# A four-layer graph network: the leftover rows of the first edge pass, gathered and copied in two halves

### What is the reference?

```python
q_exp = jnp.broadcast_to(query_embedding, (n, HIDDEN))
nq = jnp.concatenate([node_features, q_exp], axis=-1)
q = (nq @ Wq + bq).reshape(n, HEADS, HEAD_DIM)
k = (nq @ Wk + bk).reshape(n, HEADS, HEAD_DIM)
v = (node_features @ Wv + bv).reshape(n, HEADS, HEAD_DIM)
rel_bias = relation_embeddings[edge_type].reshape(-1, HEADS, HEAD_DIM)
scores = jnp.sum(q[dst] * (k[src] + rel_bias), axis=-1) / SCALE
seg_max = jnp.maximum(jax.ops.segment_max(scores, dst, num_segments=n), 0.0)
exp_s = jnp.exp(scores - seg_max[dst])
seg_sum = jax.ops.segment_sum(exp_s, dst, num_segments=n)
attn = exp_s / (seg_sum[dst] + 1e-08)
out = jax.ops.segment_sum(attn[:, :, None] * v[src], dst, num_segments=n)
return out.reshape(n, HIDDEN) @ Wo + bo
```

### What does the change do?

The buffer is handled as columns 0 to 1 and columns 2 to 3. Each half has its own count of landed gathers and its own word that it is free; GpSimd copies the indices of a half and gathers it once that half is free, and SyncE's queue copies each half after its gathers, the first half once `rows_r` is free, the second after the first has landed. `rows_r` is told ready once, after both, and VectorE's turn is as it was.

```diff
 # copy_overflow, SyncE's queue
                         with sp.Fori(0, turns) as i:
-                            sp.wait_ge(s("got_r_l0"), (t0 + i) * (32 * MORE) + 32 * MORE)
-                            sp.wait_ge(s("rows_r_free"), 1)
-                            sp.sem_inc(s("rows_r_free"), -1)
-                            sp.dma_start(rows_r, land_r).then_inc(s("moved"), 16)
-                            sp.wait_ge(s("moved"), 16)
-                            sp.sem_inc(s("moved"), -16)
-                            sp.sem_inc(s("land_r_free"), 1)
+                            for c in range(0, MORE, PAIR):
+                                sp.wait_ge(s(f"got_r_l0_{c}"), (t0 + i) * (32 * PAIR) + 32 * PAIR)
+                                if c == 0:
+                                    sp.wait_ge(s("rows_r_free"), 1)
+                                    sp.sem_inc(s("rows_r_free"), -1)
+                                sp.dma_start(rows_r[:, c:c + PAIR], land_r[:, c:c + PAIR]).then_inc(s("moved"), 16)
+                                sp.wait_ge(s("moved"), 16)
+                                sp.sem_inc(s("moved"), -16)
+                                sp.sem_inc(s(f"land_r_free{c}"), 1)
                             sp.sem_inc(s("rows_r_in"), 1)
 # gathers, GpSimd
                             with pool.Fori(0, turns) as i:
-                                pool.wait_ge(s("land_r_free"), 1)
-                                pool.sem_inc(s("land_r_free"), -1)
-                                pool.tensor_copy(idx_r[:], run_now[:].rearrange("p (k s) -> p k s", k=2)[:, :, bass.ds(i * MORE + FIRST, MORE)]).then_inc(ch.semaphore, ch.one())
-                                copied()
-                                for c in range(MORE):
-                                    pool.indirect_dma_start(land_r[:, c, 0:W0], None, source,
-                                                            bass.IndirectOffsetOnAxis(ap=idx_r[:, 0, c:c + 1].bitcast(U32), axis=0)).then_inc(s("got_r_l0"), 16)
-                                    pool.indirect_dma_start(land_r[:, c, W0:WL], None, rel_d,
-                                                            bass.IndirectOffsetOnAxis(ap=idx_r[:, 1, c:c + 1].bitcast(U32), axis=0)).then_inc(s("got_r_l0"), 16)
+                                for c in range(0, MORE, PAIR):
+                                    pool.wait_ge(s(f"land_r_free{c}"), 1)
+                                    pool.sem_inc(s(f"land_r_free{c}"), -1)
+                                    pool.tensor_copy(idx_r[:, :, c:c + PAIR], run_now[:].rearrange("p (k s) -> p k s", k=2)[:, :, bass.ds(i * MORE + FIRST + c, PAIR)]).then_inc(ch.semaphore, ch.one())
+                                    copied()
+                                    for n in range(c, c + PAIR):
+                                        pool.indirect_dma_start(land_r[:, n, 0:W0], None, source,
+                                                                bass.IndirectOffsetOnAxis(ap=idx_r[:, 0, n:n + 1].bitcast(U32), axis=0)).then_inc(s(f"got_r_l0_{c}"), 16)
+                                        pool.indirect_dma_start(land_r[:, n, W0:WL], None, rel_d,
+                                                                bass.IndirectOffsetOnAxis(ap=idx_r[:, 1, n:n + 1].bitcast(U32), axis=0)).then_inc(s(f"got_r_l0_{c}"), 16)
```

More of the change, by code:

```diff
@@ L2438, in _ @@
                     split_table()
-                    for name in ["land_r_free", "rows_r_free"]:
+                    for name in ["land_r_free0", f"land_r_free{PAIR}", "rows_r_free"]:
                         dve.sem_inc(s(name), 1)
@@ L2445, in _ @@
                     finish()
-                    for name, n in [("agg_free", 1), ("land_r_free", 1), ("rows_r_free", 1), ("land_a_free", 2)]:
+                    for name, n in [("agg_free", 1), ("land_r_free0", 1), (f"land_r_free{PAIR}", 1), ("rows_r_free", 1), ("land_a_free", 2)]:
                         dve.wait_ge(s(name), n)
```

### What does the profiler show before the change?

One profiled execution on the slowest core, in us unless ns is written; L12 is line 12 of the kernel. 1 busy time (PEld: TensorE's weight loads), 2 busy tenths in 40 slices (PEclk: granted clock), 3 DMA queues, 4 the chain that ended last, 5 costly groups with the idle time before them and its releaser, 6 DMA issues. The chain is left out here.

```text
span 7315.9 us, 113854 instructions
## 1 busy us (share of the span) xinstructions
PE 2846.8 (39%) x28649; PEld 2360.2 (32%) x28650; DVE 4583.9 (63%) x10704; ACT 1481.6 (20%) x3863; POOL 3743.2 (51%) x4525
## 2 busy tenths in 40 slices
PE   4269933366777423443234433454300000002344
PEld 3248813355666323433234422344200000000122
DVE  9757545577888456775668756677544555554334
ACT  0123301111222212222122223344311111110000
POOL 0055414555444355554555545554467776664666
PEclk9999956677888666776667766666655555555677
DMA  0024304445455333344333443334332222232345
GB/s 23 10 71 108 101 23 131 123 129 135 120 120 123 78 75 79 84 83 73 80 80 81 86 71 72 72 75 76 53 51 59 57 57 56 54 57 63 76 99 92
DMA packets 311708, 576.70 MB, mean 79 GB/s; under 512 B 139230, under 2 KB 215499, under 8 KB 291539
## 3 DMA queue, kind: packets, MB, share of 16 engines
q0 software_dynamic: 113232, 255.82, 22.1%
q1 hardware_dynamic: 160354, 278.19, 12.4%
q10 hardware_dynamic: 38049, 41.86, 1.9%
HBM read 479.10 MB, written 29.32 MB: 69 GB/s over the span
## 5 line engine op out<-in xcount | busy, mean ns | idle before, releaser
L3057 PE MATMUL bank<-tab,oh 128*128 128x136 bf16 x11700 | 923.7, 253 | 638.6 <-PEq L3049 545.0
L3057 PEld LDWEIGHTS bank<-tab,oh 128*128 128x128 bf16 x11700 | 894.5, 114 | 698.5 <-issue 698.5
L1423 PE MATMUL bank<-ident,hid 128*128 128x128 f32 x125 | 55.8, 446 | 2438.1 <-PEq L1422 2422.0
L1423 PEld LDWEIGHTS bank<-ident,hid 128*128 128x128 f32 x125 | 22.7, 182 | 2484.8 <-issue 2484.8
L2794 POOL DMA_INDIRECT land_a<-table,idx_a x624 | 653.1, 1047 | 228.2 <-issue 166.4
L2814 POOL DMA_INDIRECT land_r<-table,idx_r x492 | 537.4, 1092 | 283.8 <-POOLq L2784 192.5
L2980 ACT ACTIVATE rows<-bank 128x408 f32<-128x408 f32 x936 | 399.2, 515 | 770.5 <-ACTq L2979 767.0
L2905 DVE TENSOR_TENSOR prod<-prod 128x128 f32<-128x128 f32 (+4 forms) x621 | 537.1, 865 | 14.5
L2891 DVE TENSOR_TENSOR prod<-rows,bank 128x5376 f32<-128x5376 f32 x75 | 431.6, 5754 | 52.6 <-DVEq L2890 52.6
L3316 PE MATMUL bank<-tab_l,oh_l 128*128 128x384 bf16 x1250 | 263.2, 381 | 385.8 <-PEq L3310 354.8
L2603 PE MATMUL bank<-tab_l,oh_l 128*128 128x128 bf16 x3846 | 358.5, 232 | 125.1 <-PEq L2566 121.8
(11 more groups left out here) (512 smaller groups left out, 8232.4 us busy)
## 6 DMA issues: line engine op xcount, KB each, us to landing
loc<-el_loc SPq DMA_DIRECT2D x78, 1088.0 KB, 5.7
loc_l<-el_loc SPq DMA_DIRECT2D x52, 1088.0 KB, 6.6
typ_l<-el_typ SPq DMA_DIRECT2D x52, 672.0 KB
rows_r<-land_r SPq DMA_DIRECT2D x246, 136.0 KB
landings_l<-landings_l SPq DMA_DIRECT2D x41, 784.0 KB
attr<-in_edge_attr ACTq DMA_DIRECT2D x75, 343.8 KB
land_a<-table,idx_a POOLq DMA_INDIRECT x936, 2.5
land_r<-table,idx_r POOLq DMA_INDIRECT x492, 3.7
```

The source lines that it names most:

```text
L3057: last = pe.matmul(got[g % full][:, (c - of[0]) * W1:(c - of[0] + 1) * W1], oh[:, o], tab[:, t, x], start=n == 0, stop=n == len(parts) - 1 ...
```

### How long did it take before?

| what | before |
|---|---|
| time, median of 3 runs | 7306.48 us (7304.84 to 7309.16) |
| the profiled execution: its time, its span | 7317.68 us, 7315.9 us |
| first edge pass, from its first gathers of leftovers to its last block | about 1140 to 2460 us of the span |
| busy in that stretch | VectorE 994.94 us, TensorE 806.39 us, GpSimd 629.46 us of 1320.00 |
| granted clock in that stretch | 0.78 |
| a copy of `land_r`, first edge pass | 41 of 784.0 KB |
| a copy of a half of `land_r`, second layer | 246 of 136.0 KB |

### What was predicted before the run?

VectorE was taken to bound the first edge pass, the change acting on its wait for `rows_r`. Second turns +8.4, third turns -2.8, fourth and fifth turns -9.6 gave about -4 us: 7302.5 us, range 7291 to 7315 us.

### Faster or slower?

Run time stayed within half a per cent, down by 0.32%.

With the change the kernel takes 7286.10 us (median of 9 runs, 7275.13 to 7289.38), the kernel before 7304.98 us beside it (9 runs, 7302.91 to 7318.07). The ratio is 0.9968, 95% interval 0.9957 to 0.9978: 18.9 us faster, where 4 us and no change that counts had been forecast. The profiled execution took 7283.59 us.

A forecast was written before the change was run, and what follows sets the result against it.

The forecast's parts named there:

- VectorE bounds the first edge pass: First edge pass: VectorE sets its length, and the change acts where VectorE waits for `rows_r`; no size of its own.
- the blocks with one turn of leftovers don't move: Fifteen one-turn blocks of the first edge pass: the copy lands long before VectorE comes to it, so nothing moves.
- the second turns lose: Six two-turn blocks: two serial half copies of 3.1 us each against about 4.1 whole; 1.4 us lost each, +8.4 us.
- third turns gain 0.7 us each: Third turns in four blocks: 21.0 us in halves against about 4.1 + 17.6 us, 0.7 us gained each, -2.8 us.
- the fourth and fifth turns of the first block gain 9 to 10 us together: First block's last two turns: gathers and copies overlap fully, 12.5 and 13.5 us a turn for 17.7, -9.6 us.
- the sum is -4 us: Whole kernel: +8.4 - 2.8 - 9.6, about -4 us, to 7302.5 us; within 0.2% had chance 0.75.
- The strongest way to slower: Copy time nearly all fixed: two-turn blocks lose 3.4 us each, third turns 1.3; about 7324 us; slower by over 0.2%: 0.13.

### Why was the prediction wrong?

**That VectorE bounds the first edge pass, and that the change acts on its wait for the copied rows: right.** This wait fell from 131.1 to 123.9 us, and the second layer began 7.4 us earlier, at 2479.29 instead of 2486.73 us.

**That the blocks with one turn of leftovers don't move: right.** Their waits stayed at 0.34 us.

**That the second turns lose, because two half copies go one after the other once VectorE has freed the destination: right, the size somewhat high.** 1.4 us was forecast for each of six two-turn blocks, 8.4 in all; their waits, 4.12 us in one and 4.93 to 5.00 us in five, became 5.86 to 5.91 us, 6.4 us more in all. A half of 392 KB took 2.8 us and not the estimated 3.1. With the wait between the two copies taken out, the second turns waited 4.2 to 4.7 us, which shows that the order of the two copies is what they paid for. From a copy's issue to the queue's next load of a list, a whole copy of 784 KB took 4.26 us and a half 3.18: halving took 1.1 us off, and by these two about 2.1 us (an estimate, the step to the next load included) stays whatever the size. The Trainium skill (DMA: Bandwidth & Descriptors, Anatomy of one DMA) gives a DMA that GpSimd issues a fixed part of about 2.0 us that size doesn't change; these copies are issued by SyncE, and the trace shows a fixed part of about that size for them.

**That third turns gain 0.7 us each, the second turn in front of them counted in: too small.** In the three blocks of three turns the waits of the second and third turn together fell by 1.4, 2.2 and 1.0 us; in the first block they rose by 0.3 us. That is 4.2 us gained in the four blocks, for 2.8 forecast.

**That the fourth and fifth turns of the first block gain 9 to 10 us together: right.** Their waits fell from 12.40 and 12.51 to 6.63 and 8.88 us, 9.4 us. With both halves freed together, the same turns wait 12.2 us again and the first pass is as long as before (1355.5 and 1355.9 us, against 1348.8 with the change). So the gain is the early freeing of the first half, which lets gathers run beside the copy of the other.

**That the sum is -4 us: the first pass came to -7.2 us of waits (+6.4, -4.2 and -9.4 for the forecast +8.4, -2.8 and -9.6), and the step that failed is one left unsaid, that the rest of the kernel keeps its length.** It was put at nothing without a reason. The main cause of the measured 18.9 us is that the untouched code behind the first pass got shorter, by about 11 us; the change's own part is the smaller one. This is what the runs show for the two:

- The change's own part is 7 to 8 us in the first pass, 1355.9 to 1357.4 us in the three traces of the unedited kernel before and 1348.8 and 1349.1 us in the two of the changed kernel.
- The rest of the 18.9 us, about 11 (an estimate: the medians' difference less the traces'), lies in code behind it that the change doesn't touch, and as much comes without the change. In another comparison, with the unedited kernel before at 7291.55 us, ten operations of VectorE, taken up by its idle time at the end of the first pass, made it 10.4 us faster, 7281.15 us. On the same chip the kernel with both halves freed together, which gains nothing in the first pass, was 11.5 us faster, 7280.06 us. With the same ten operations in both, the changed kernel (7275.52 us) was 5.6 us faster than the kernel before (7281.15 us): near the 4 us that had been forecast.

In the traces of edited kernels, eight in all, the untouched passes of the second layer are shorter than in the three of the unedited one: 907 to 912 us for 913 to 914 in the first, 894 to 897 for 898 to 901 in the second. The largest piece is in the third, where the unedited kernel took 900.9, 901.6 and 881.9 us in three traces and the edited ones, the changed kernel's two traces among them, 880 to 884. In the two long ones TensorE was busy 392 to 394 us between 4300 and 5200 us at a mean granted clock of 0.65, in the short one of the kernel before 370 us at 0.68. As the granted clock stood at one of two levels, 1.2 or 2.4 GHz, these means say that it was at the upper one for some 30% and 36% of the stretch. The profiled execution on which the forecast rested, 7317.68 us, had the long pass.

How the 18.9 us between the medians divide among these passes isn't shown. The two executions traced with the long pass took 7317.68 and 7319.17 us, but the median of the kernel before beside the changed one was 7304.98 us, and none of that kernel's executions between 7295 and 7317 us was traced. The changed kernel's 14 timed executions took 7275.13 to 7289.60 us, the 9 of the kernel before beside the first of them 7302.91 to 7318.07. Against the one trace of the kernel before with the short pass (7294.43 us, the fastest of its ten, on a chip of its own) the changed kernel (7283.59 and 7282.95 us) is still 11 us faster, 7.2 and 5.7 us of it before the second layer begins.

**The strongest way to slower, 7324 us if a half copy costs nearly as much as a whole: excluded** by the 2.8 us. (With the fourth and fifth turns' gain of 9.6 us kept, its terms give 7322.)

**What stays open.** Why the edited kernels run the untouched passes faster, and what makes the third pass long, isn't shown. An earlier start of the second layer doesn't settle it: delayed until that layer began at 2488.6 us, the changed kernel still had the short pass in its trace, but three of its ten executions took 7300 to 7311 us. The start of the third pass itself could decide, and no run tests it: it began at 4300.1 and 4303.4 us in the two traces with the long pass and at 4297.0 us or earlier in the nine with the short one. The kernel before with 7 us of absorbed extra work, in ten runs 7279.11 to 7284.65 us, avoided the long times too, on a chip where the unedited kernel spread over 7286 to 7309 us.

### What carries over to other kernels?

Split a landing buffer for what its early part sets free, and count what splitting costs where the destination comes free last: the parts' fixed times then stand one behind the other. Here the early freeing paid 5.8 and 3.6 us in the fourth and fifth turns of a block, and the splitting cost about 1.1 us in each two-turn block. And before a gain of some tenths of a per cent is put down to a change, look whether untouched passes kept their length in several traces of both kernels: here half of the 34 us between the first two traces was one pass that the unedited kernel ran in 882 or 901 us. A second check is an edit that should cost nothing, put into both kernels: here it alone was worth 10.4 us in the kernel before, and with it in both the change was worth 5.6 us.

### What did the runs show of the hardware that was not expected?

The same program, with its second layer begun at 2486.73 us in one execution and at 2486.48 us in another, ran the third pass of that layer in 900.9 and 881.9 us, 19 us apart, with granted clocks of 0.65 and 0.68 in it. The pass is one where VectorE waits for bursts of matmuls with idle TensorE between them. A piece of its timeline in the first trace of the kernel before, the tenth of the pass's blocks with such a burst:

```profile
4721.02 0.45 PE L1423 MATMUL bank<-ident,hid 128*128 128x128 f32 x1 [16.80 <-PEq L1422]
...
4727.71 5.11 PE L3057 MATMUL bank<-tab,oh 128*128 128x136 bf16 x54 [2.39 <-PEq L3049]
4735.78 8.63 PE L3057 MATMUL bank<-tab,oh 128*128 128x136 bf16 x96 [2.96 <-PEq L3049]
```

and in the third trace:

```profile
4721.55 5.84 PE L3057 MATMUL bank<-tab,oh 128*128 128x136 bf16 x96 [3.16 <-PEq L3049]
4744.36 0.45 PE L1423 MATMUL bank<-ident,hid 128*128 128x128 f32 x1 [16.97 <-PEq L1422]
```

The same 96 matmuls took 8.63 us in one and 5.84 us in the other. After some 16 to 17 us with no matmul each block starts its bursts anew, and how much of them runs at the upper of the two levels differs from execution to execution. The 19 us build up between 4320 and 4840 us; in the last nine blocks both executions keep the same pace. The Trainium skill (TensorE: Matmul & The Clock Gate, HAM oscillation) tells of kernels whose TensorE falls back to the low clock between bursts, again and again; this pass agrees, with a mean of 0.65 or 0.68 between the two levels, and shows beyond it that one program can fall back more in one execution than in another, for ten blocks and more.

The time also hung on the chip: the unedited kernel had medians of 7291.55, 7299.45, 7304.98, 7305.50 and 7313.30 us beside the others, a spread of 21.8 us, more than the 18.9 us measured for the change.

Ten operations of VectorE, 7.2 us in all, at the end of the first pass cost nothing there: its idle time in front of the next layer fell from 42.99 to 36.27 us, and the whole kernel became 10.4 us faster.
